# New turn numbers for the stages of a graph-attention kernel, in the tables of single groups

### Which function is being tuned?

```python
x: (64, 128, 384)   adj: (64, 128, 128) bool   Wq, Wk, Wv, Wf: (384, 384)
h = maximum(layernorm(x), 0)
q, k, v = heads(h @ Wq + bq), heads(h @ Wk + bk), heads(h @ Wv + bv)      # 6 heads of 64
scores = einsum('bhqd,bhkd->bhqk', q, k) / sqrt(64)
probs = softmax(scores + where(adj, 0, -9e15))
ctx = einsum('bhqk,bhkd->bhqd', probs, v)      # back to (64, 128, 384)
y = x + (ctx @ Wf + bf)
```

### Which lines change?

Only entries of `OWN_TURNS` differ. `TURNS`, the bank tables, the stages' functions and the loop's bounds stay as they were, and so do the instructions and the engine of each. Groups 0 to 6 have new numbers for items ahead of the loop, groups 7 to 9 for a few, and groups 10 to 15 for items behind it. No item from 40000 to 59999 has another number. A cut of the diff, with the entries that matter for the text below:

```diff
     0: {
-        "keep_busy": (39040, 39070, 39230), "sum_rows": (39050, 39090, 39150, 39200),
-        "turn_first": (39060, 39080, 39100, 39110), "first_q": (39120, 39130, 39140, 39160),
+        "keep_busy": (39040, 39070, 39080), "sum_rows": (39050, 39110, 39170, 39200),
+        "turn_first": (39060, 39090, 39100, 39130), "first_q": (39120, 39140, 39150, 39160),
...
-        "reduce_bias": (38220,), "first_moments": (38230, 38270, 38290, 38330),
+        "first_moments": (38220, 38270, 38290, 38330), "reduce_bias": (38230,),
...
-        "scale": (38300, 38460, 38490, 38640), "first_lo": (38320, 38410, 38420, 38430),
+        "scale": (38300, 38450, 38550, 38620), "first_lo": (38320, 38410, 38430, 38470),
...
-        "bias_sum": (39220, 39230), "set_ones": (39250, 39260), "residual": (39300, 39310, 39320, 39330),
+        "set_ones": (39190, 39380), "bias_sum": (39240, 39250), "residual": (39290, 39300, 39310, 39320),
...
     1: {
-        "values_hi": (28830, 29010, 29080, 29170), "normalize": (28640, 28650, 28670, 28700),
+        "values_hi": (28910, 29010, 29090, 29150), "normalize": (28620, 28650, 28680, 28700),
-        "normed_lo": (29240, 29270, 29280, 29290),
+        "normed_lo": (29230, 29260, 29270, 29280),
...
     12: {
-        "ctx_hi": (-19110, -19030, -18990, -18900),
+        "ctx_hi": (-19090, -19080, -18930, -18910),
...
     13: {
-        "exponentials": (-29100, -29050, -28870, -28840), "ctx_hi": (-28800, -28790, -28650, -28640),
+        "exponentials": (-29050, -29030, -28920, -28820), "ctx_hi": (-28860, -28740, -28660, -28630),
...
     14: {
-        "qk_hi": (-39010, -38950, -38940, -38890, -38880, -38860),
+        "qk_hi": (-38960, -38950, -38940, -38870, -38850, -38840),
-        "transpose_probs": (-39450, -39440, -39390, -39330), "residual": (-39320, -39260, -39240, -39180),
+        "transpose_probs": (-39450, -39410, -39360, -39330), "residual": (-39390, -39300, -39290, -39180),
         "transpose_ctx": (-39340, -39310, -39300, -39270), "store": (-39200, -39190, -39180, -39170),
     15: {
-        "normalize": (-48960, -48930, -48920, -48910),
+        "normalize": (-48980, -48970, -48890, -48880),
-        "ctx_lo": (-49150, -49140, 10060, 10110), "residual": (-49130, -49120, -49110, -49100),
+        "ctx_lo": (-49140, -49130, 10060, 10110), "residual": (-49150, -49120, -49110, -49100),
         "transpose_probs": (-49320, -49290, -49280, -49260),
...
```

More of the change, by code:

```diff
@@ new lines @@
+        "weight_rest": (38360, 38390, 38400, 38500, 38510, 38530, 38580, 38600, 38610, 38360, 38360, 38360),
+        "scale_bias": (38370, 38590), "reduce_rows": (38480, 38480, 38560),
+        "qk_lo": (38630, 38640, 38650, 38690, 38700, 38710), "values_lo": (38660, 38680, 38760, 38950),
+        "score_unscale": (38670,), "additive_mask": (38720,), "output_bias": (38730,),
+        "mask_scores": (38740, 38750, 38800, 38860), "largest_score": (38770, 38780, 38930, 38940),
+        "normalize_ctx": (38990, 39080, 39190, 39240), "output_unscale": (39090,),
@@ new lines @@
+        "finish": (39260, 39360, 39370, 39380),
+        "weight_abs": (38370, 38380, 38390, 38430, 38440, 38450, 38370, 38370, 38370, 38370, 38370, 38370),
+        "first_hi": (38400, 38470, 38480, 38490),
+        "weight_hi": (38410, 38420, 38460, 38500, 38510, 38520, 38590, 38600, 38610, 38740, 39020, 39030),
+        "bias_term": (38530, 38540, 38550), "qk_hi": (38560, 38570, 38580, 38630, 38640, 38690),
+        "values_hi": (38660, 38670, 38710, 38780),
+        "weight_scaled": (38750, 38750, 38750, 38750, 38750, 38750, 38750, 38750, 38750, 38750, 38760, 39160),
@@ new lines @@
+        "exponentials": (38800, 38830, 39040, 39050), "probs_hi": (38840, 38900, 39060, 39070),
+        "ctx_hi": (39100, 39110, 39250, 39260), "first_inverse": (39170, 39180, 39200, 39210),
+        "set_ones": (39190, 39380), "bias_sum": (39240, 39250), "residual": (39290, 39300, 39310, 39320),
+        "probs_lo": (39390, 39400, 39460, 39470), "ctx_lo": (39480, 39510, 39580, 39590),
+        "weight_lo": (39490, 39490, 39490, 39490, 39490, 39490, 39490, 39490, 39490, 39490, 39500, 39520),
+        "transpose_second": (39500, 39510, 39520, 39530), "transpose_probs": (39540, 39550, 39580, 39590),
@@ L92 @@
[L92 to L97, removed]
@@ L121 @@
-    3: {
[L122 to L134, removed]
-    },
@@ L136 @@
-    4: {
[L137 to L141, removed]
-    },
@@ new lines @@
+        "aggregate": (28540,), "shift": (28570,), "qk_lo": (28920, 28970, 28980, 29000, 29010, 29020),
+        "values_lo": (28960, 29040, 29130, 29170), "additive_mask": (28850,),
+        "mask_scores": (29050, 29060, 29110, 29120), "largest_score": (29100, 29140, 29150, 29200),
+        "normalize_ctx": (29280, 29420, 29430, 29500), "finish": (29530, 29540, 29680, 29690),
+        "qk_hi": (28880, 28890, 28920, 28970, 28990, 29000), "normalize": (28620, 28650, 28680, 28700),
+        "values_hi": (28910, 29010, 29090, 29150), "exponentials": (29080, 29270, 29280, 29350),
@@ new lines @@
+        "probs_hi": (29120, 29300, 29340, 29370), "ctx_hi": (29450, 29460, 29540, 29580),
+        "inverse_deviation": (29220,), "normed_lo": (29230, 29260, 29270, 29280),
+        "residual": (29330, 29340, 29350, 29360), "probs_lo": (29530, 29610, 29620, 29630),
+        "ctx_lo": (29670, 29680, 29730, 29750), "transpose_probs": (29620, 29670, 29680, 29690),
+        "transpose_ctx": (29740, 29750, 29790, 29800), "store": (29820, 29830, 29900, 29910),
+    },
+    2: {
+        "project_qk": (19440, 19460, 19470, 19480, 19510, 19520), "project_v": (19560, 19570, 19680, 19760),
+        "scores": (19580, 19590, 19600), "weigh_values": (19740, 19780, 19830, 19930),
+        "project_out": (19900, 19910, 19990, 20040), "statistics": (18790, 18810, 18820, 18830),
+        "aggregate": (18840,), "shift": (18870,), "qk_lo": (19160, 19180, 19210, 19220, 19230, 19250),
+        "values_lo": (19300, 19310, 19490, 19610), "additive_mask": (19270,),
+        "mask_scores": (19320, 19330, 19390, 19400), "largest_score": (19340, 19350, 19410, 19510),
+        "normalize_ctx": (19550, 19630, 19720, 19880), "finish": (19860, 19870, 19990, 20050),
+        "qk_hi": (19140, 19170, 19190, 19210, 19220, 19240), "normalize": (18930, 18940, 18950, 18960),
+        "values_hi": (19310, 19320, 19500, 19600), "load": (18720, 18730, 18770, 18790),
+        "exponentials": (19380, 19390, 19490, 19640), "load_mask": (18810,),
+        "probs_hi": (19400, 19480, 19530, 19660), "ctx_hi": (19680, 19690, 19800, 19910),
+        "inverse_deviation": (19370,), "normed_lo": (19410, 19420, 19430, 19440),
+        "residual": (19600, 19640, 19650, 19660), "probs_lo": (19690, 19700, 19720, 19840),
+        "ctx_lo": (19830, 19850, 19890, 19960), "transpose_probs": (19760, 19770, 19780, 19870),
+        "transpose_normed": (19560, 19570), "transpose_ctx": (19850, 19860, 19920, 19940),
+        "store": (19970, 19980, 20020, 20040),
+    },
@@ new lines @@
+    3: {
+        "project_qk": (9630, 9640, 9670, 9700, 9710, 9750), "project_v": (9770, 9850, 9860, 9890),
+        "scores": (9790, 9800, 9840), "weigh_values": (9940, 9980, 10090, 10120),
+        "statistics": (8880, 8890, 8900, 8910), "aggregate": (9030,), "shift": (9070,),
+        "qk_lo": (9560, 9570, 9580, 9590, 9600, 9620), "values_lo": (9640, 9730, 9770, 9810),
+        "additive_mask": (9290,), "mask_scores": (9650, 9660, 9710, 9820), "largest_score": (9670, 9700, 9740, 9890),
+        "normalize_ctx": (9900, 10000, 10140, 10180), "qk_hi": (9410, 9470, 9510, 9520, 9550, 9610),
+        "normalize": (9130, 9180, 9200, 9230), "values_hi": (9630, 9700, 9770, 9790),
+        "load": (8820, 8850, 8860, 8870), "exponentials": (9670, 9720, 9780, 9980), "load_mask": (8980,),
+        "probs_hi": (9740, 9750, 9950, 9990), "ctx_hi": (9920, 10000, 10140, 10210), "inverse_deviation": (9450,),
+        "normed_lo": (9540, 9550, 9560, 9570), "residual": (9740, 9770, 9810, 9820),
+        "probs_lo": (9860, 9870, 9980, 9990), "ctx_lo": (9970, 10010, 10060, 10110),
+        "transpose_probs": (9880, 9890, 9960, 9990), "transpose_normed": (9630, 9640),
+    },
@@ new lines @@
+    4: {
+        "project_qk": (-130, -120, -80, -50, -40, -30), "statistics": (-560, -550, -540, -530), "aggregate": (-520,),
+        "shift": (-480,), "qk_lo": (-170, -90, -80, -50, -40, -20), "additive_mask": (-150,),
+        "qk_hi": (-190, -180, -120, -110, -70, -60), "normalize": (-440, -430, -410, -380),
+        "load": (-670, -580, -570, -560), "load_mask": (-710,), "inverse_deviation": (-290,),
+        "normed_lo": (-240, -220, -210, -200), "residual": (-100, -90, 0, 20), "transpose_normed": (-190, -160),
+    },
@@ new lines @@
+    5: {
+        "statistics": (-10250, -10240, -10220, -10210), "aggregate": (-10200,), "shift": (-10160,),
+        "additive_mask": (-10070,), "normalize": (-10170, -10160, -10140, -10130),
```

(89 more changed lines are left out.)

144 lines of the change are left out of this document (23 added, 121 removed).

### What does the profiler show before the change?

One profiled execution on the slowest core, in us unless ns is written; L12 is line 12 of the kernel. 1 busy time (PEld: TensorE's weight loads), 2 busy tenths in 40 slices (PEclk: granted clock), 3 DMA queues, 4 the chain that ended last, 5 costly groups with the idle time before them and its releaser, 6 DMA issues.

```text
span 468.1 us, 12797 instructions
## 1 busy us (share of the span) xinstructions
PE 455.7 (97%) x4449; PEld 272.0 (58%) x4450; DVE 372.0 (79%) x740; ACT 364.4 (78%) x822; POOL 305.9 (65%) x308
## 2 busy tenths in 40 slices
PE   6989999999999999999999999999999999999996
PEld 2754656565565655656565565656556565555664
DVE  5999988878886886968688696886969687786964
ACT  5779899976979698795968969587796685996760
POOL 4279487875767857576684857747674866464682
PEclk9999999999999999999999999999999999999999
DMA  8256669999995979969597695967999875796996
GB/s 295 71 100 132 128 131 173 215 198 184 204 198 118 194 174 148 213 145 221 117 210 168 146 221 122 216 157 136 188 157 195 154 156 129 138 147 156 173 176 211
DMA packets 219614, 78.55 MB, mean 168 GB/s; under 512 B 199472, under 2 KB 219568, under 8 KB 219568
## 3 DMA queue, kind: packets, MB, share of 16 engines
q1 hardware_dynamic: 209200, 65.63, 72.1%
q10 hardware_dynamic: 10368, 12.33, 9.5%
HBM read 16.19 MB, written 12.58 MB: 61 GB/s over the span
## 4 chain that ended last, share of the span: by engine, by line
PE 84%; ACT 4%; DMA 3%; DVE 3%; issue 2%; SPq 2%; POOL 1%; ACTq 0%; DVEq 0%; POOLq 0%
PE ps L1068 26%; PE ps L1069 26%; PE ps L1070 26%; PE ps L1130 6%; ACT masked L791 1%; DMA w_raw<-in_Wk 1%; SPq L613 1%; DMA ht_parts<-h_pairs 1%; DVE masked L918 1%; DMA ct_parts<-ctx_parts 1%; ACT qkt_hi L777 1%; ACT h_sb L768 1%; ACT h_pairs L766 1%; POOL h_pairs L678 0%; POOL probs_parts L693 0%
## 5 line engine op out<-in xcount | busy, mean ns | idle before, releaser
L693 POOL TENSOR_TENSOR probs_parts<-masked,probs_parts 128x768 f16<-128x768 f32 x64 | 105.0, 1648 | 54.5 <-ACT probs_parts L806 54.3
L791 ACT ACTIVATE masked<-masked,neg_max 128x128 f32<-128x128 f32 x384 | 118.7, 391 | 19.7 <-DVE neg_max L927 18.5
L1068 PE MATMUL ps<-ht_parts,w_hi 128*128 128x512 f16 (+1 forms) x315 | 111.8, 361 | 1.4 <-DMA ht_parts<-h_pairs 1.0
L1070 PE MATMUL ps<-ht_parts,w_lo 128*128 128x512 f16 (+1 forms) x315 | 111.9, 361 | 0.0
L1069 PE MATMUL ps<-ht_parts,w_hi 128*128 128x512 f16 (+1 forms) x315 | 111.9, 361 | 0.0
L899 DVE SCALAR_TENSOR_TENSOR qkt_lo<-ps,bias_qk,qkt_hi 128x512 f16<-128x512 f32 x96 | 68.6, 742 | 13.9 <-ACT qkt_hi L777 13.8
L699 POOL TENSOR_TENSOR ctx_parts<-ctx_sb,ctx_parts 128x384 f16<-128x384 f32 x62 | 56.8, 921 | 33.5 <-ACT ctx_parts L812 33.0
L688 POOL TENSOR_TENSOR x_bf<-x_sb,b_out 128x384 f32<-128x384 f32 x64 | 63.2, 999 | 23.0 <-DVE y_sb L950 22.9
L777 ACT ACTIVATE qkt_hi<-ps,bias_qk 128x512 f16<-128x512 f32 x96 | 62.8, 677 | 13.1 <-PE ps L1070 13.0
L918 DVE SCALAR_TENSOR_TENSOR masked<-ps,score_unscale,mask 128x384 f32<-128x384 f32 x128 | 70.9, 609 | 1.3 <-PE ps L1130 1.3
L678 POOL TENSOR_TENSOR h_pairs<-h_sb,h_pairs 128x384 f16<-128x384 f32 x60 | 56.5, 949 | 15.1 <-ACT h_sb L768 14.8
(11 more groups left out here) (92 smaller groups left out, 902.5 us busy)
## 6 DMA issues: line engine op xcount, KB each, us to landing
x_sb<-in_x ACTq DMA_DIRECT2D x56, 192.0 KB, 2.8
y<-y_sb SPq DMA_DIRECT2D x56, 192.0 KB, 2.6
x_sb<-in_x SPq DMA_DIRECT2D x8, 192.0 KB, 5.7
y<-x_bf SPq DMA_DIRECT2D x8, 192.0 KB, 3.3
pt_parts<-probs_parts SPq DMA_TRANSPOSE x64, 4.1
ct_parts<-ctx_parts SPq DMA_TRANSPOSE x62, 3.0
adj_sb<-in_adj ACTq DMA_DIRECT2D x14, 64.0 KB, 2.4
w_raw<-in_Wk SPq DMA_DIRECT2D x1, 576.0 KB, 6.4
```

The costliest lines, as they stand in the source:

```text
L693: nc.gpsimd.tensor_tensor(probs_parts[b][:, 1, :], probs[b], probs_parts[b][:, 0, :], ALU.subtract).then_inc(probs_split, 1)
L791: last = nc.scalar.activation(masked[b][:, u, :], masked[b][:, u, :], ACT.Exp, bias=neg_max[b][:, u:u + 1])
L1068: nc.tensor.matmul(to, a_hi, b_hi, start=first, stop=False)
L1070: return nc.tensor.matmul(to, a_lo, b_hi, start=False, stop=last)
```

### How fast was the old version?

| what | value |
|---|---|
| time, median of 3 runs | 470.89 us (469.98 to 471.25) |
| the profiled execution: time, span of its profile | 470.06 us, 468.1 us |
| VectorE busy | 372.0 us (79%) |
| ScalarE busy | 364.4 us (78%) |
| GpSimd busy | 305.9 us (65%) |
| chain that ended last, by engine | PE 84%, ACT 4%, DMA 3%, DVE 3%, issue 2%, SPq 2%, POOL 1% |

### Faster or slower?

Faster: a run takes 0.82% less time than it did.

The median fell from 470.43 us to 466.56 us (seven runs each). The ratio is 0.9918, with a 95% interval from 0.9896 to 0.9941, so the new order is 2.8 to 4.9 us faster. The profiled span fell from 468.1 to 465.1 us.

A forecast was written before the change was run, and what follows sets the result against it. TensorE was taken to bound the kernel, busy 455.7 us of 468.1 us. The terms 0.3 + 0.7 - 0.3 = 0.7 us off 470.9 us gave 470.2 us, with a range from 468.4 to 472.3 us.

The forecast's parts named there:

- 12.4 us of idle time: Whole kernel: TensorE is busy 455.7 of 468.1 us, so only 12.4 us are open to the other engines' order.
- 2.4 us for the first normalized graph: TensorE's wait at the start: first moments moved ahead of the bias reduction may shorten it, counted as 0.3 us gained.
- The 0.8 us for a weight scale: TensorE's wait for a weight scale: listed among 6.6 us of waits a new order can reach, with no gain counted.
- the second group's 1.0 us: TensorE's wait for the transposed second group: expected to stay, its last normalization still behind the same evictions on ScalarE.
- 0.7 us would go ahead of group 14: Group 14: exponentials leave their place ahead of the last query and key eviction, so the 1.0 us wait falls about 0.7 us.
- the tail and the 1.2 us for the transposed context: Near the end: SyncE's order of transposes is as before, so the 1.2 us wait and the tail stay.
- the small moves: The rest of the moves, in both directions: put at plus 0.3 us of time.

### Why was the prediction right in direction and wrong in size?

The main cause of the measured 3.9 us: in the old order some of VectorE's instructions ran into an instruction of GpSimd and were held until it ended, and the new order mostly avoids this. Above their own lengths the shifts of the normalization, the masks, the low halves of the weights and the scaled biases took 11.1 us in the trace of before and 2.4 us in that of after, and VectorE's busy time fell by the same 8.7 us (372.0 to 363.3 us). The time fell where TensorE waits for VectorE. Most of it is in the start: with the new numbers of groups 0 to 7 alone the kernel was 2.7 us faster (ratio 0.9941, 0.9919 to 0.9964), and TensorE came from its first query projection to the scores of group 1 in 37.82 us instead of 40.29 us, 2.47 us sooner.

The last weight scale, which the second value projection needs, came 14.3 us behind the first query projection before and 11.1 us in after. With GpSimd's two additions of the bias terms alone put back into their old place in after, it came at 13.3 us, the scores of group 0 started 2.03 us later and the ratio went from 0.9918 to 0.9968. So with the hold put back, most of the 2.47 us is lost. The shift of group 1 shows it best: it took 0.94 us in before and ended 0.02 us behind GpSimd's addition, and 0.16 us in after, with GpSimd idle. The Trainium skill, page "SBUF — State Buffer", section "Who interferes with whom", says that a VectorE instruction with two SBUF inputs contends with a GpSimd instruction that reads SBUF, that one in a mode with two ports contends with GpSimd too, and that whichever comes first blocks the other for its whole length. The trace agrees: beside that shift, VectorE's 128 instructions that scale and mask the scores, with one input in PSUM, took 597 to 619 ns in after, wherever they stood.

The hold is not the whole cause. With TensorE's new order of the start alone the kernel took 476.95 us, 7.1 us more than before. With the new order of the four other engines alone it took 471.88 us, 2.1 us more, although nothing was held up to the scores of group 1: VectorE stood idle for 1.77 us until TensorE, in its old order, brought the row sums for the last scale. With the two additions alone moved away in the old order, the scores of group 0 came 0.9 to 1.1 us earlier behind the first query projection than in the profiles with the old start, and the time was still that of before (ratio 1.0011, 0.9995 to 1.0027): the second group's transposes landed no earlier, TensorE waited 2.35 us for them, and the next shift and mask were held as before (1.59 and 1.78 us). So the new order of TensorE and that of the other engines gain together, and neither does alone.

Point by point:

- That TensorE bounds the kernel, that only its 12.4 us of idle time are open, and that the loop stays as it is: right. From one group's scores to the next the loop takes 27.76 us in both traces, but for one step of 27.85 us in after. TensorE's idle time is 8.8 us in after.
- Of 2.4 us for the first normalized graph, 0.3 us was counted. This wait was 1.86 to 2.38 us in four profiles with the old start and 1.65 to 2.22 us in three with the whole new one. The two overlap, so nothing there can be laid to the change.
- The 0.8 us for a weight scale was listed and then put at nothing without a reason. This is the step that failed. It had to be asked why the scale came so late: VectorE's queue ahead of it held three instructions at two to six times their own length, with GpSimd busy beside each. With them free, VectorE's queue changed and TensorE reordered, this wait and a smaller one of 0.3 us behind it went, and the way from the first query projection to the scores of group 0 became 1.35 us shorter.
- That the second group's 1.0 us would stay, since its last normalization still stands behind the same evictions: wrong in the outcome, and this is the second term that failed. The place in the queue was the same, and the normalization's last instruction started even closer ahead of the scores of group 0 (0.8 us instead of 1.2 us). Yet the wait went, and the way from the scores of group 0 to those of group 1 became 1.13 us shorter. Two things differ there: the last transfer of the transposes took 3.6 us instead of 5.4 us, and VectorE's shift and mask took 0.16 and 0.39 us instead of 1.59 and 1.28 us. The transfer alone does not explain it: with only the new numbers of groups 8 to 15 it took 4.1 us and TensorE did not wait for it, but for VectorE, 1.05 us, and the step was 21.39 us as in before (21.42 us). That the hold is the cause here too is likely and not shown, since no run took it away by itself.
- That 0.7 us would go ahead of group 14, because the exponentials leave their place ahead of the last eviction of queries and keys: the size was near (1.04 us of wait, 1.21 us of the step), and the reason is at best a part. A shift of VectorE that was done only at 399.0 us had stopped ScalarE for 3.70 us, of which 1.9 us were holds and the rest its place in the queue. With this shift alone moved forward in the old order, and the exponentials where they were, the step fell from 28.96 to 27.76 us and the ratio was 0.9977 (0.9956 to 0.9998). The exponentials did leave their place in after; whether that alone would have done it was not tried.
- That the tail and the 1.2 us for the transposed context would stay: right, the wait is 1.2 us in both.
- That the small moves would cost 0.3 us: near. The three profiles with the new numbers of groups 8 to 15 have 0.2 us more in the steps to groups 11 and 12 and a new wait of 0.2 us for transposed probabilities near the end, and the six others have neither. The 0.4 us that the trace of after loses at group 4 is not there with the new start alone (28.02 us), so it is no sure part of the change.

The sum missed 1.35 and 1.13 us in the start and had 0.3 us there in their place. So the direction was right in part by luck: the larger part of the gain came from waits that the forecast put at nothing. The term at group 14 is clear in the traces, but the time with the new numbers of groups 8 to 15 alone is not clear of noise (ratio 0.9991, 0.9969 to 1.0013). The profiles differ by 3.1 us, the medians by 3.9 us (interval 2.8 to 4.9 us).

What stays open: which moves of VectorE and ScalarE the new TensorE order needs beside the free GpSimd, and what the hold ahead of group 1's scores and the exponentials' place ahead of group 14 are worth by themselves. This was not tried item by item.

### What carries over to other kernels?

When an instruction of VectorE shows several lengths for one shape, as the shift here with 0.16 to 1.59 us, look at what GpSimd does at that moment before taking the length as its cost: the shortest is its own, and the difference is a wait that the list of waits does not show. A wait that the profile names must be followed through the queue of the engine that ends it, since what stands ahead there is what can be moved. In this kernel, whose bottleneck is busy for 97%, a whole new order for TensorE alone or for the others alone lost, while one shift moved forward on VectorE gained 0.2% (ratio 0.9977). Queues that were fitted to each other are best moved together, and compared stretch by stretch against a ruler on the bottleneck engine.

### What did the runs show of the hardware?

VectorE's shift of four numbers per partition took 0.15 to 0.18 us without a hold and up to 1.59 us beside GpSimd (both in before), the mask 0.39 to 0.42 us (after) and up to 1.60 us (before). The trace counts the time as busy, not as idle. The 64 maxima of the scores, which also use SBUF alone, took 0.92 to 0.95 us wherever they stood. GpSimd pays too: its 0.92 us instruction took 1.10 to 1.33 us when it started while a mask or a low half of the weights was running, and ended 0.76 to 0.78 us behind it.

A wait of 2.35 us of TensorE, 34 us into the run with the two additions moved away, was followed by 3.4 us at the lower of its two clock levels (1.2 instead of 2.4 GHz) and cost 1.65 us more than itself. The wait of 0.99 us at the same place in before had no such effect; the clock stood at 1.00 there. Nor had the wait of 2.38 us for the first normalized graph in before, with the clock at 1.00 up to 12 us; so the length of a wait does not tell by itself whether the clock falls.
